# A recurrent cell and a quantised feed-forward block: negations and spreads reordered on GpSimd, rows of h moved to ScalarE

**Trace summary.** The page is one execution under the profiler, slowest core; times in us unless marked ns, Lnnn a source line. Parts: engine busy times, 40 slices in busy tenths (PEclk is TensorE's granted clock), DMA queues, the critical chain, the costliest instruction groups (busy, mean ns, idle before and its releaser), DMA issues. The chain is left out here.

```text
span 422.5 us, 5106 instructions; the slowest of 8 cores (419.4 to 422.5 us)
## 1 busy us (share of the span) xinstructions
PE 347.8 (82%) x1660; PEld 255.5 (60%) x1660; DVE 394.4 (93%) x614; ACT 380.4 (90%) x825; POOL 98.0 (23%) x75
## 2 busy tenths in 40 slices
PE   7757686684875697999899899896988879999697
PEld 5657575574764575585585575574576564665356
DVE  8999899899899999899999999999989899999984
ACT  9886898898999999989989989988899999998991
POOL 1663122022023222116116116116012020000001
PEclk9975998997797589899999999998899999999699
DMA  7500000000000000000000000000000000000000
GB/s 199 183 2 1 0 2 0 0 2 1 2 0 0 2 2 0 1 2 1 0 2 0 0 2 1 0 2 1 0 2 1 0 2 0 0 2 0 0 0 26
DMA packets 1898, 4.62 MB, mean 11 GB/s; under 512 B 464, under 2 KB 1104, under 8 KB 1744
## 3 DMA queue, kind: packets, MB, share of 16 engines
q1 hardware_dynamic: 1872, 4.30, 3.6%
HBM read 4.04 MB, written 0.26 MB: 10 GB/s over the span
## 5 line engine op out<-in xcount | busy, mean ns | idle before, releaser
L669 ACT ACTIVATE x_links<-x_links 128x384 f32<-128x384 f32 x163 | 84.5, 529 | 0.0
L400 POOL TENSOR_SCALAR x_links<-x_links 128x1016 f32<-128x1016 f32 x22 | 35.4, 1609 | 150.7 <-DVE x_links L906 145.4
L916 DVE TENSOR_REDUCE h_sums<-h_links 128x8 f32<-128x3064 f32 (+3 forms) x18 | 56.1, 3126 | 0.0
L505 PE MATMUL side<-hs_all,wT 128*128 128x512 f32 x96 | 49.1, 622 | 8.5 <-ACT gate L709 5.4
L906 DVE TENSOR_TENSOR_SCAN x_links<-keep,x_grid_part 128x1024 f32<-128x1024 f32 x22 | 50.8, 2311 | 1.5 <-ACT x_grid_part L637 1.5
L906 DVE TENSOR_TENSOR_SCAN h_links<-keep,h_grid_part 128x1024 f32<-128x1024 f32 x22 | 49.1, 2275 | 0.3 <-ACT h_grid_part L637 0.3
L477 PE MATMUL h_prod<-ones,bias_in 128*128 128x512 f32 x154 | 41.1, 414 | 5.4 <-ACT h_links L645 5.4
L294 POOL TENSOR_TENSOR x_diag<-mask,x_piece 128x2048 fp32r<-128x2048 f32 x10 | 36.5, 3656 | 32.0 <-DVE h_links L906 31.4
L651 ACT ACTIVATE x_links<-x_links 128x512 int8<-128x512 uint8 x22 | 42.9, 1948 | 0.5
L645 ACT COPY x_links<-x_prod 128x512 f32<-128x512 f32 x44 | 36.7, 855 | 6.7 <-PE x_prod L455 6.2
L455 PE MATMUL x_prod<-x_diag,st_hh 128*128 128x256 f32 x88 | 35.0, 397 | 4.8 <-ACT x_grid_part L637 4.8
(11 more groups left out here) (214 smaller groups left out, 1025.3 us busy)
## 6 DMA issues: line engine op xcount, KB each, us to landing
hs_all<-in_xT_all SPq DMA_DIRECT2D x1, 2048.0 KB, 11.2
gate<-in_w_ffn SPq DMA_DIRECT2D x1, 576.0 KB, 12.5
gate<-in_x_rep SPq DMA_DIRECT2D x1, 352.0 KB, 2.9
gate<-in_wx_rep SPq DMA_DIRECT2D x1, 256.0 KB, 3.8
gate<-in_wh_rep SPq DMA_DIRECT2D x1, 256.0 KB, 4.9
xT_own<-in_xT_own SPq DMA_DIRECT2D x1, 256.0 KB, 12.6
out<-o_sum SPq DMA_DIRECT2D x2, 128.0 KB, 1.7
wx<-in_wx SPq DMA_DIRECT2D x1, 64.0 KB, 3.8
```

The source lines that it names most:

```text
L400: nc.gpsimd.tensor_scalar(minus_slots(c)[:, rows, 0:P - 1], prefix_slots(c)[:, rows, 0:P - 1], -1.0, 1.0, ALU.mult, ALU.mult).then_inc(don ...
L505: nc.tensor.matmul(side[n % SIDE_BANKS], wT[:, j, m, :], token_chunk(c), start=True, stop=True).then_inc(y_ready, 1)
L669: nc.scalar.activation(row, row, ACT.Copy, accum_out=xw[:, u, n:n + 1]).then_inc(x_scalar_rows, 1)
L916: return v.tensor_reduce(h_sums[:, rows], links[H][:, rows, 0:CHAIN - 1], AX.X, ALU.add)
```

**Starting point.**

| | before |
|---|---|
| time, median of 3 (lowest to highest) | 425.44 us (423.93 to 428.04) |
| the profiled execution's own time | 424.6 us |
| its span on the slowest core | 422.5 us (all cores 419.4 to 422.5) |
| VectorE (DVE) busy | 394.4 us, 93% |
| ScalarE (ACT) busy | 380.4 us, 90% |
| TensorE (PE) busy | 347.8 us, 82% |
| GpSimd (POOL) busy | 98.0 us, 23% |
| granted TensorE clock, slowest core | 0.919 |

**Computes.**

```python
# x: (128, 32, 128), cond: (128, 128); _L0_cond_ref
xw = jnp.einsum('ntd,dh->nth', x, Wx) + b
def step(prev_h, xw_t):
    next_h = jnp.tanh(xw_t + prev_h @ Wh)
    return (next_h, next_h)
_, hs = jax.lax.scan(step, h0, jnp.swapaxes(xw, 0, 1))       # 32 steps
...
# _L0_ffn_ref on hs: weights in 4 bits by blocks of 32, activations in 16 bits by their absolute peak
x = act_qdq(x)
up = act_qdq(x @ lpbq_dequant(w_up).T)
gate = act_qdq(x @ lpbq_dequant(w_gate).T)
sig = fixed_qdq_u16(jax.nn.sigmoid(gate))
gate = act_qdq(gate * sig)
o = act_qdq(gate * up)
return o @ lpbq_dequant(w_down).T
# the result is x + that
```

**Patch.** In steps 1 to 3, GpSimd now spreads x for the step after next as soon as both halves of x's prefix sums are there, before it negates the second half of x; it also negates the second half of h, which ScalarE did before. In steps 5 to 8, GpSimd negates the second half of h first, then waits for the next step's scan of x, and then negates the first half. ScalarE sums more rows of h: 4, 7 and 5 instead of 1, 4 and 2 in steps 1 to 3, and 10 instead of 8 in steps 5 to 8, where the last two come from the first half. VectorE's reductions leave out the same rows.

```diff
--- before.py
+++ after.py
@@ -314,8 +314,10 @@
         X_BANKS = 2
         HALVES = ((0, 1), (2, 3))
 
-        SCALAR_H_ROWS = {1: 1, 2: 4, 3: 2, 4: 2, 5: 8, 6: 8, 7: 8, 8: 8}
+        SCALAR_H_ROWS = {1: 4, 2: 7, 3: 5, 4: 2, 5: 10, 6: 10, 7: 10, 8: 10}
         SCAN_X_EARLY = range(FIRST_TILE_STEP + 1, PEAK_STEP + 1)
+        SPREAD_X_EARLY = range(1, FIRST_TILE_STEP)
+        SCALAR_NEGATES_LATE_H = (0, FIRST_TILE_STEP)
         POOL_NEGATES_H = range(FIRST_TILE_STEP + 1, PEAK_STEP + 1)
         VECTOR_ROWS = {0: OWN // 2, 9: 3, 10: 2}
         ROWS_IN_SLOT = {(0, 2): range(0, 3), (0, 3): range(3, 6)}
@@ -410,23 +412,28 @@
             pool.wait_ge(weights_ready[H], len(PARTS_OF_WEIGHTS))
             negate(X, 0, 0, x_negated)
             for t in range(EXACT):
-                if t:
+                if t in SPREAD_X_EARLY:
+                    pool.wait_ge(prefix_ready[X], PARTS * (t + 1))
+                    x_diagonal(t + 2)
+                    pool.wait_ge(prefix_ready[H], PARTS * (t + 1))
                     negate(X, t, 1, x_negated)
+                elif t:
+                    negate(X, t, 1, x_negated)
+                    pool.wait_ge(prefix_ready[H], PARTS * (t + 1))
                 else:
                     pool.wait_ge(x_ready, 2)
-                pool.wait_ge(prefix_ready[H], PARTS * (t + 1))
-                if t == 0:
+                    pool.wait_ge(prefix_ready[H], PARTS)
                     negate(X, t, 1, x_negated)
                     x_diagonal(1)
+                if t not in SCALAR_NEGATES_LATE_H:
+                    negate(H, t, 1, h_negated[1])
+                if t in SCAN_X_EARLY:
+                    pool.wait_ge(prefix_ready[X], PARTS * (t + 1) + 1)
                 if t in POOL_NEGATES_H:
                     negate(H, t, 0, h_negated[0])
                 if t in SCAN_X_EARLY:
-                    pool.wait_ge(prefix_ready[X], PARTS * (t + 1) + 1)
-                if t in POOL_NEGATES_H or t > PEAK_STEP:
-                    negate(H, t, 1, h_negated[1])
-                if t in SCAN_X_EARLY:
                     negate(X, t + 1, 0, x_negated)
-                if t + 2 < EXACT:
+                if t + 2 < EXACT and t not in SPREAD_X_EARLY:
                     x_diagonal(t + 2)
                 if t + 1 < EXACT and t not in SCAN_X_EARLY:
                     negate(X, t + 1, 0, x_negated)
@@ -671,10 +678,14 @@
             def fold_h_rows(u):
 
                 act.wait_ge(low_copied[H], G * (u + 1))
-                act.wait_ge(h_negated[1], u + 1)
-                for n in range(OWN - SCALAR_H_ROWS[u], OWN):
-                    row = links[H][:, n, 0:CHAIN - 1]
-                    nc.scalar.activation(row, row, ACT.Copy, accum_out=h_sums[:, n:n + 1]).then_inc(h_rows_summed, 1)
+                early = OWN // 2 - max(0, SCALAR_H_ROWS[u] - OWN // 2)
+                for rows, done in ((range(max(OWN // 2, OWN - SCALAR_H_ROWS[u]), OWN), h_negated[1]),
+                                   (range(early, OWN // 2), h_negated[0])):
+                    if rows:
+                        act.wait_ge(done, u + 1)
+                    for n in rows:
+                        row = links[H][:, n, 0:CHAIN - 1]
+                        nc.scalar.activation(row, row, ACT.Copy, accum_out=h_sums[:, n:n + 1]).then_inc(h_rows_summed, 1)
 
             def x_grid(u, g):
                 copy_grid(X, x_prod[:, g % X_BANKS, :], g, u)
@@ -790,7 +801,7 @@
                 for i, half in enumerate(HALVES):
                     for g in half:
                         copy_low(H, h_prod[:, g, :], g, t)
-                    if t not in POOL_NEGATES_H and (i == 0 or t <= PEAK_STEP):
+                    if t in SCALAR_NEGATES_LATE_H or (i == 0 and t not in POOL_NEGATES_H):
                         negate_h(t, i)
                 if t == 0:
                     make_x_odd(0, 1)
```

**Effect.** The kernel now needs 1.3% more time.

| | before | after |
|---|---|---|
| time, median | 425.07 us (4 runs) | 430.08 us (4 runs, 429.81 to 430.33) |
| ratio, 95% interval | | 1.013 (1.0108 to 1.0153) |
| spans of the cores, mean of 8 | 421.1 us | 425.4 us |
| slowest span | 422.5 us | 428.3 us |
| VectorE, ScalarE, GpSimd busy (slowest core) | 394.4, 380.4, 98.0 us | 390.7, 384.7, 102.7 us |

The kernel became 1.3% slower. The time lies in the stated range, 0.8 us above 429.3 us (1.01 x 425.07), where "slower by over 1%" begins. VectorE did become less busy, by 3.7 us, and the time went the other way.

The account below looks back on a forecast made before the run. The prediction took ScalarE and the TensorE work chained to it as the bound, VectorE close behind: 425.4 + 2.8 (steps 1, 2) - 0.6 (step 3) + 1.0 - 0.6 (steps 5 to 8) = 428.0 us, range 422.5 to 431.0.

Parts of the forecast that it names:

- That ScalarE and TensorE carry steps 1 and 2: Steps 1 and 2: ScalarE's rows of h end near 104.2 instead of 102.68, moving z, whatever VectorE saves.
- the negation is worth nothing there: Steps 1 and 2: without its 1.60 us negation ScalarE still waits until 96.34 for the recurrence product behind eight clock fillers.
- The size for steps 1 and 2: Steps 1 and 2: 1.4 us lost in each, +2.8 us together.
- VectorE's saving: Three rows fewer, 1.25 us a step: no help in steps 1 and 2, counted in part in step 3, -0.6 us.
- The steps with tiles: Steps 5 to 8: ScalarE ends 0.25 us later each, +1.0 us; VectorE's shorter fold credited 0.15 a step, -0.6 us.
- a time near 431 us: Slower case: step 3 and VectorE's tile-step credit give nothing, and ScalarE's rows push the recurrence past the next grid copies.

**Why the prediction was right, and where it missed.**

**The main cause.** The change made the kernel 5.0 us slower (430.08 against 425.07 us, ratio 1.013). Steps 1 and 2 took 31.27 and 31.88 us before and 33.13 and 33.63 after. In them ScalarE, with the TensorE products that wait for it, is what ends last, and ScalarE got three more rows of h to sum, 0.5 us each. The negation of 1.6 us that it gave to GpSimd in exchange lay just ahead of a point at which ScalarE waits for TensorE, whose recurrence product stood behind eight clock fillers (products that only keep TensorE's clock). The wait grew from 0.26 to 1.73 us. With only the rows of these two steps put back, the kernel took 425.68 us, ratio 1.0016 (0.9985 to 1.0048) to before; with the negation given back to ScalarE instead it stayed at 430.02; with the product moved ahead of the fillers it took 426.50.

**That ScalarE and TensorE carry steps 1 and 2, and that the negation is worth nothing there: right.** The prediction read this off three rows of the timeline of step 2: the fillers begin when the low copies end, the copy that needs the product came 2.60 us later, and ScalarE was already early by 0.26 us. From the start of the spread of h to ScalarE's last row of h, step 2 grew by 1.51 us and step 1 by 1.50: three rows, and nothing came back.

The prediction let the loss reach the next step through z, from 102.97 to 104.2 us in step 2, and took this reading of step 2 for step 1 too. In step 1 z came only 0.43 us later after its start, and yet the step grew by 1.86. What joins the engines at the end of both steps is the next spread of h, which needs the h quarters from TensorE. Their products stand behind a recurrence product that waits for ScalarE. The end of step 1 on core 5, before and then after:

```profile
71.12 0.17 DVE L936 SCALAR_TENSOR_TENSOR z<-h_sums,xw 128x16 f32<-128x16 f32 x1
...
82.70 0.49 PE L484 MATMUL side<-hs_all,wx 128*128 128x128 f32 x2 [0.68 <-ACT hs_all L688]
...
83.17 1.04 PE L567 MATMUL h_prod<-h_split,select 128*128 128x16 f32 x8
...
84.24 2.35 DVE L294 TENSOR_TENSOR h_diag<-mask,h_prod 128x1024 fp32r<-128x1024 f32 x2 [0.83 <-PE h_prod L567]
```

```profile
70.82 0.17 DVE L947 SCALAR_TENSOR_TENSOR z<-h_sums,xw 128x16 f32<-128x16 f32 x1 [2.09 <-ACT h_links L688]
...
83.48 0.49 PE L491 MATMUL side<-hs_all,wx 128*128 128x128 f32 x2 [0.67 <-ACT hs_all L699]
...
83.95 1.04 PE L574 MATMUL h_prod<-h_split,select 128*128 128x16 f32 x8
...
85.03 2.35 DVE L294 TENSOR_TENSOR h_diag<-mask,h_prod 128x1024 fp32r<-128x1024 f32 x2 [1.94 <-PE h_prod L574]
```

VectorE's wait for the quarters before that spread was 0.68 us at the end of step 1 and 0.84 at the end of step 2 before the change, and 2.11 and 1.09 after it (mean of eight cores). So VectorE had time to spare in both steps, with and without the change.

**The size for steps 1 and 2: too small.** The prediction said 2.8 us for both, and the loss was 3.6. Its 1.4 us a step does not follow from its own rows: ScalarE's last row ends 1.5 us later, and z stood 0.29 us behind that row in step 2 before and after. The rows are 3.0 us of the loss. The rest, 0.35 us in step 1 and 0.25 in step 2, came after the rows, between ScalarE's last row and the next spread of h (14.33 to 14.68 us and 13.42 to 13.67, mean of eight cores); the prediction had no term for this. It is where TensorE runs at the lower of its two granted clocks, 0.50 or 1.2 GHz. With ScalarE later, TensorE stood idle longer before its next product, 4.89 us instead of 3.38 in step 1 (the same on cores 0 and 5). On core 0 the clock then stayed low longer. First the windows of the kernel before, then of the changed one (the columns are busy time of PE, PEld, DVE, ACT and POOL, then the granted clock):

```profile
72.00:76.00 4.00, 2.38 (x13) 2.02 (x13) 3.96 (x16) 3.11 (x4) 0.00 (x0) 0.85 0.00 0
76.00:80.00 4.00, 2.69 (x18) 2.11 (x18) 3.86 (x14) 4.00 (x16) 0.00 (x0) 1.00 0.00 0
```

```profile
72.00:76.00 4.00, 3.82 (x16) 3.21 (x15) 4.00 (x14) 2.62 (x3) 0.00 (x0) 0.50 0.00 0
76.00:80.00 4.00, 3.28 (x13) 2.96 (x14) 3.83 (x15) 3.63 (x12) 0.00 (x0) 0.50 0.00 0
```

The Trainium skill has the same direction on its page "TensorE: Matmul & The Clock Gate", What's actually happening: "the default state is throttled, and activity releases the throttle." The trace agrees in that the clock is at 0.50 after the idle stretch and back at 1.00 only after a run of products. The stretch of step 1 was 14.7 to 14.8 us in all three kernels with four rows in step 1, and 14.3 in the two with one row. Within the changed kernel, the three cores that stood at 0.50 for 8.0 to 10.0 us of it took 14.96 to 14.98 us, and the five with 3.4 to 5.4 us took 14.49 to 14.54. Against it stand core 5, on which the stretch took 14.5 us before and after while the low clock lasted 2 us longer, and the cores with 3.4 us of low clock before the change, which took 13.65 to 14.50 us. Single cores vary from 13.65 to 15.65 over all kernels, and no run held the clock apart from the rows. So the clock as a cause of these 0.6 us is likely in part and not shown.

**That VectorE's saving is worth nothing where it doesn't end last: right in steps 1 and 2, not followed through in step 3.** The prediction took 0.6 us off for step 3, in which VectorE sums three rows less (1.25 us) and the negation pays for ScalarE's rows. Step 3 went from 29.76 to 29.80 us. This is the step of the prediction that failed. The trace of before had the answer: VectorE already waited for ScalarE ahead of z there, 0.59 us, and now it waits 2.27. Timelines of step 3, core 5, before and after:

```profile
133.58 0.18 DVE L936 SCALAR_TENSOR_TENSOR z<-h_sums,xw 128x16 f32<-128x16 f32 x1 [0.59 <-ACT h_links L677]
```

```profile
136.07 0.17 DVE L947 SCALAR_TENSOR_TENSOR z<-h_sums,xw 128x16 f32<-128x16 f32 x1 [2.27 <-ACT h_links L688]
```

**The steps with tiles: right.** The prediction had ScalarE 0.25 us longer per step (a wait of 0.75 us for GpSimd gone, two rows added), VectorE's gain mostly turned into a wait for the h quarters, and 0.4 us lost over steps 5 to 8. Measured over steps 5 to 8 were 0.3 us. ScalarE's last row of h ended 0.15 us later in its step. In steps 5 to 7 z came 0.7 us sooner, and the step still grew by 0.09 to 0.11 us; step 8 didn't change. VectorE's wait before it spreads h grew from 0.61 to 1.01 us at the end of step 6 (core 5), before and after:

```profile
241.93 2.35 DVE L294 TENSOR_TENSOR h_diag<-mask,h_prod 128x1024 fp32r<-128x1024 f32 x2 [0.61 <-PE h_prod L567]
```

```profile
244.64 2.35 DVE L294 TENSOR_TENSOR h_diag<-mask,h_prod 128x1024 fp32r<-128x1024 f32 x2 [1.01 <-PE h_prod L574]
```

**The sum.** Forecast were 428.0 us from 425.4, or +2.6; measured is +5.0. Of the missing 2.4, 0.8 is in steps 1 and 2, 0.6 in step 3. The last z is 3.7 us later and the mean span 4.2, so 0.56 us came behind the last z, in the feed-forward part, which the change doesn't touch. It is all on three cores. From the last z to the end, the five others took 69.3 to 69.4 us after the change, and cores 0, 2 and 6 took 71.86, 71.86 and 70.74 (69.3 to 70.1 on all cores before). On these three alone TensorE's granted clock fell to 0.50 for 3.4 us just before the last z. Core 2, the slowest, and then core 3, after the change:

```profile
352.00:356.00 4.00, 4.00 (x12) 3.11 (x11) 4.00 (x2) 3.94 (x16) 0.00 (x0) 0.57 0.00 0
```

```profile
352.00:356.00 4.00, 4.00 (x16) 2.63 (x14) 3.76 (x10) 3.85 (x9) 0.00 (x0) 1.00 0.00 0
```

With the rows of steps 1 and 2 put back, one core still had this stretch, and it took 71.88 us. So it also comes without the added rows, and whether the change makes it more frequent is not shown by one profile of each kernel. The prediction had no term for it, nor for its part in the slowest core, which sets the time.

The prediction also named a time near 431 us, for the case that step 3 and the tile steps give nothing and ScalarE pushes the recurrence past the next step's grid copies. The measured 430.08 is close to it by another way: step 3 gave nothing, but the tile steps came out as in the sum. The range of 422.5 to 431.0 held the time with 0.9 us to spare, and the chances put 0.64 on "within 1%" and 0.21 on what happened.

**What to carry to other kernels.**

Work taken off an engine shortens nothing if the engine's next instruction waits for another one: look for the next wait behind the removed work, and ask what starts the thing waited for. If that start doesn't move, the freed time is lost, and work added in exchange behind the wait is paid in full. Idle time ahead of the instruction that joins the engines tells which of them carries the step, and it has to be the last such join: before the change VectorE didn't wait at all before z in step 1 (the first operation of the exact tanh), but stood 0.7 us ahead of the spread of h that ends the step. An engine that is 93% busy need not carry it.

**What the runs showed of the hardware that was not expected.**

The first operation of tanh (z, 16 elements a partition, both inputs in SBUF) took 0.16 or 0.17 us in steps 5 to 7 before and 0.57 to 0.64 after. In each of these steps, on all eight cores, it ended 0.03 or 0.04 us behind the end of GpSimd's spread of x, which it now overlapped. Step 6 after the change, core 5:

```profile
227.77 3.69 POOL L294 TENSOR_TENSOR x_diag<-mask,x_piece 128x2048 fp32r<-128x2048 f32 x1
...
230.90 0.60 DVE L947 SCALAR_TENSOR_TENSOR z<-h_sums,xw 128x16 f32<-128x16 f32 x1
```

The spread ends at 231.46 and z at 231.50; before, the spread ended at 228.75 and z began at 228.98. So of the 0.7 us by which z began sooner, some 0.4 went into standing behind GpSimd. The Trainium skill, page "GPSIMD Engine Reference", Specifications, says that GpSimd shares its SBUF interfaces with VectorE, with contention for VectorE instructions in a 2-port mode or with two SBUF inputs. The trace agrees, and adds that a short operation stood until the long one of GpSimd was over. The reductions of VectorE that ran beside the same spread did not grow (3.32 us for eight rows with it and 3.32 beside a negation).

In step 2 one operation on the weights (one input, 1152 elements) took 0.75 us before and 1.91 after, where it was started during GpSimd's negation. Step 2, core 5, before and then after:

```profile
98.59 1.58 POOL L400 TENSOR_SCALAR x_links<-x_links 128x1016 f32<-128x1016 f32 x1 [2.29 <-DVE x_links L906]
...
100.06 0.75 DVE L1040 TENSOR_SCALAR gate<-gate 128x1152 f32<-128x1152 f32 x1
```

```profile
98.86 1.57 POOL L402 TENSOR_SCALAR x_links<-x_links 128x1016 f32<-128x1016 f32 x1 [2.33 <-DVE x_links L917]
...
99.14 1.91 DVE L1051 TENSOR_SCALAR gate<-gate 128x1152 f32<-128x1152 f32 x1
```

The negation ends at 100.43 and the operation 0.62 us later, so it looks as if it had stood through the negation and then run. Before the change it began 0.11 us ahead of the negation's end and ended 0.64 us behind it, which fits. With the rows put back, VectorE came to it at the same place as before, and it took 0.75 or 0.76 us on all eight cores; with the negation of h back on ScalarE, and with the recurrence product ahead of the fillers, it began early in GpSimd's negation of x and took 1.90 to 1.94. VectorE waited 2.03 us for ScalarE afterwards, so this cost nothing here. No run took GpSimd's operation away to prove it.
